# Running the left-over rows of a fused attention and expert kernel as one stage of 256-row blocks

**Trace summary.** The page is one execution under the profiler, slowest core; times in us unless marked ns, Lnnn a source line. Parts: engine busy times, 40 slices in busy tenths (PEclk is TensorE's granted clock), DMA queues, the critical chain, the costliest instruction groups (busy, mean ns, idle before and its releaser), DMA issues. The chain is left out here.

```text
span 9431.7 us, 212875 instructions
## 1 busy us (share of the span) xinstructions
PE 8575.2 (91%) x73576; PEld 4834.2 (51%) x73576; DVE 6136.2 (65%) x11995; ACT 4553.3 (48%) x6962; POOL 3743.7 (40%) x4982
## 2 busy tenths in 40 slices
PE   4466669999999999999999999999999999899989
PEld 3333345555555555555555555555555555444457
DVE  7888887667767777677767766777777774222212
ACT  3466665555555555555555555555555554101001
POOL 0055554444444444444444444444444443111111
PEclk8656669999999999999999999999999999999999
DMA  9942135444445555444445544454455545444444
GB/s 366 340 180 98 57 97 144 144 135 145 138 137 147 147 142 147 142 136 143 141 138 147 147 142 141 137 144 140 139 146 146 146 141 146 148 152 164 157 160 172
DMA packets 455277, 1433.19 MB, mean 152 GB/s; under 512 B 90088, under 2 KB 110568, under 8 KB 454128
## 3 DMA queue, kind: packets, MB, share of 16 engines
q1 hardware_dynamic: 360240, 1132.12, 36.0%
q0 software_dynamic: 94016, 287.65, 12.8%
HBM read 1034.41 MB, written 408.21 MB: 153 GB/s over the span
## 5 line engine op out<-in xcount | busy, mean ns | idle before, releaser
L872 PE MATMUL e_y<-e_xt,e_w 128*128 128x512 f16 x14520 | 3519.6, 380 | 0.1
L958 ACT ACTIVATE a_p<-a_sc,a_escale 128x512 f32<-128x512 f32 x2048 | 1406.8, 687 | 2296.2 <-PE a_sc L705 2218.1
L1185 POOL TENSOR_TENSOR a_pl<-a_p,a_ph 128x512 f16<-128x512 f32 x1024 | 1283.5, 1254 | 2753.4 <-ACT a_ph L959 2753.4
L1351 DVE TENSOR_REDUCE a_nmax<-a_mx 128x2 f32<-128x512 f32 x2048 | 1403.9, 687 | 1111.5 <-PE a_mx L722 1099.7
L872 PEld LDWEIGHTS e_y<-e_xt,e_w 128*128 128x128 f16 x14520 | 1373.5, 98 | 1368.9 <-issue 13.9
L893 PE MATMUL e_y<-e_w,e_yt 128*128 128x512 f16 x7480 | 1863.2, 379 | 41.2 <-DVE e_yt L1514 41.2
L959 ACT ACTIVATE a_ph<-a_sc,a_escale 128x512 f16<-128x512 f32 x2048 | 1395.5, 681 | 0.0
L705 PE MATMUL a_sc<-a_qs,a_ks 128*128 128x512 f16 x2048 | 837.6, 409 | 294.8 <-ACT a_ph L959 269.0
L893 PEld LDWEIGHTS e_y<-e_w,e_yt 128*128 128x128 f16 x7480 | 695.3, 97 | 697.7 <-issue 65.0
L722 PE MATMUL a_mx<-a_ks,a_qs 96*128 96x256 f16 x4096 | 853.1, 292 | 106.8 <-DVE a_nmax L1351 105.2
L1365 DVE COPY a_qs<-a_tr 64x1024 f16<-64x1024 f16 (+1 forms) x1024 | 702.6, 686 | 178.7 <-issue 64.1
(11 more groups left out here) (238 smaller groups left out, 11570.7 us busy)
## 6 DMA issues: line engine op xcount, KB each, us to landing
e_w<-w_parts SPq DMA_DIRECT2D x935, 512.0 KB, 3.4
f_w<-w_parts SPq DMA_DIRECT2D x153, 512.0 KB, 5.0
w_parts<-w_parts SPq DMA_DIRECT2D x136, 512.0 KB, 4.6
h_w<-w_parts SPq DMA_DIRECT2D x136, 512.0 KB, 5.9
a_x<-in_x SPq DMA_DIRECT2D x64, 1024.0 KB, 4.9
a_xres<-in_x SPq DMA_DIRECT2D x64, 1024.0 KB, 7.8
out<-a_xres SPq DMA_DIRECT2D x64, 1024.0 KB, 7.7
xn_parts<-a_xhl SPq DMA_DIRECT2D x64, 1024.0 KB, 9.7
```

Of the source, the lines that this page charges most:

```text
L872: last = pe.matmul(Y[:, bank, :], w1r[:, t % RING, h, pw, :], xT[:, px, h, :], start=r == 0, stop=r == 3 * HT - 1)
L958: act.activation(PF[:, q, :], SC[:, :], ACT.Exp, scale=escale[:, sp_:sp_ + 1])
L1185: pool.tensor_tensor(PL[:, kv % 2, q // 2, q % 2, :], PF[:, q, :], PH[:, kv % 2, q // 2, q % 2, :], ALU.subtract).then_inc(n["p_low"], 1)
L1351: dve.reduce_max(nmax[:, half, kv * G + 2 * gp:kv * G + 2 * gp + 2], MX[:, q % 2, :, :], AX.X, negate=True).then_inc(n["maxed"], 1)
```

**Starting point.**

- median of 3 runs: 9437.08 us (9429.67 to 9439.09)
- profiled execution: 9433.45 us
- its span, first to last instruction: 9431.7 us
- mean granted TensorE clock: 0.944
- busy share: TensorE matmuls, weight loads, VectorE, ScalarE, GpSimd: 91%, 51%, 65%, 48%, 40%
- HBM read and written: 1034 MB and 408 MB

**Computes.**

```python
x = x + xattn(layernorm(x), ctx_512, ctx_512)          # 32 query heads on 8 key/value heads
xf = layernorm(x).reshape(-1, 1024)                     # 16384 tokens
topk_vals, topk_idx = top_k(xf @ router_w.T, 2)         # 8 experts, 2 per token
w = softmax(topk_vals)
gate, up = split(x_sorted @ w1[e].T)                    # 2 x 704 columns
y = (silu(gate) * up) @ w2[e].T                         # back to 1024
x = x + sum over the two experts of w * y
```

**Modification.** The two tables become one. `schedule` rounds every expert's count up to blocks of 256 and lays them all out in `table`; the pairs and the cap on the 512-row table go. `run_experts` runs once, as stage `h` with 256 rows per block. The table has (4608 - 8) // 256 + 8 = 25 blocks, which is enough for any split of the rows over the experts. `run_experts`, `lay_out` and the mixed loop are not touched.

```diff
-def schedule(nc, next_slot, taken, table, half_table, capacity):
+def schedule(nc, next_slot, taken, table, size, capacity):
...
-    n_blocks, n_halves = table.shape[1], half_table.shape[1]
-    n_most = max(n_blocks, n_halves)
+    n_most = table.shape[1]
...
-            step(dve.tensor_scalar(count_i[:, :], count[:, :], float(BLOCK // 2 - 1), None, ALU.add))
-            step(dve.tensor_single_scalar(halves_i[:, :], count_i[:, :], (BLOCK // 2).bit_length() - 1,
+            step(dve.tensor_scalar(count_i[:, :], count[:, :], float(size - 1), None, ALU.add))
+            step(dve.tensor_single_scalar(blocks_i[:, :], count_i[:, :], size.bit_length() - 1,
                                           ALU.arith_shift_right))
-            step(dve.tensor_single_scalar(pairs_i[:, :], halves_i[:, :], 1, ALU.arith_shift_right))
-            step(dve.tensor_copy(halves[:, :], halves_i[:, :]))
-            step(dve.tensor_copy(pairs[:, :], pairs_i[:, :]))
-            lay_out(table, n_blocks, BLOCK, pairs, first)
-            step(dve.tensor_scalar(capped[:, :], ends[:, :], float(n_blocks), None, ALU.min))
-            step(dve.tensor_tensor(placed[:, :], capped[:, 1:E + 1], capped[:, 0:E], ALU.subtract))
-            step(dve.scalar_tensor_tensor(out=left[:, :], in0=placed[:, :], scalar=-2.0, in1=halves[:, :],
-                                          op0=ALU.mult, op1=ALU.add))
-            step(dve.scalar_tensor_tensor(out=first_left[:, :], in0=placed[:, :], scalar=float(BLOCK),
-                                          in1=first[:, :], op0=ALU.mult, op1=ALU.add))
-            lay_out(half_table, n_halves, BLOCK // 2, left, first_left)
+            step(dve.tensor_copy(blocks[:, :], blocks_i[:, :]))
+            lay_out(table, n_most, size, blocks, first)
...
-    most_halves = (rest - E) // (BLOCK // 2) + E
-    n_blocks = (most_halves - (E - 1)) // 2
-    n_halves = max(E, most_halves - 2 * n_blocks)
+    size = BLOCK // 2
+    n_blocks = (rest - E) // size + E
...
-        schedule(nc, next_slot, taken, table, half_table, capacity)
-        run_experts(nc, "f", BLOCK, out_rows, xn_parts, slots, table, w1_parts, w2_parts, scales, ident16, T, E)
-        run_experts(nc, "h", BLOCK // 2, out_rows, xn_parts, slots, half_table, w1_parts, w2_parts, scales,
-                    ident16, T, E)
+        schedule(nc, next_slot, taken, table, size, capacity)
+        run_experts(nc, "h", size, out_rows, xn_parts, slots, table, w1_parts, w2_parts, scales, ident16, T, E)
```

More of the change, by code:

```diff
@@ L1614, in schedule @@
         count_i = sb("s_count_i", [P, E], I32)
[L1615 to L1622, removed]
+        blocks_i = sb("s_blocks_i", [P, E], I32)
+        blocks = sb("s_blocks", [P, E], F32)
         ends = sb("s_ends", [P, E + 1], F32)
@@ L2036, in attention_and_experts @@
         table = sb("table", [P, n_blocks, 2], I32)
-        half_table = sb("half_table", [P, n_halves, 2], I32)
         make_constants(nc, ident, ident16, strict, ones16, expert_order, tok, next_slot, taken, capacity)
```

**Estimate beforehand.** TensorE's products and its waits at stage starts and once per block bound the kernel; scheduling -4.3, stage start -6.6, body -1214.3 + 1143.9, stalls +23.9 sum to -57.4 us, giving 9378 us, range 9358 to 9402.

**Effect.** Run time went down by 0.54%.

The changed kernel takes 9387.08 us, median of 4 runs (9384.13 to 9387.67), against 9438.08 us before: a ratio of 0.9946, 95% interval 0.9932 to 0.9959, so it is faster by more than the 0.2% that can be told.

A forecast was written before the change was run, and what follows sets the result against it.

The forecast's parts named there:

- Scheduling: Steps ahead of the stage: second layout, cap and pairs removed, remaining layout grows to 200 elements; net -4.3 us.
- the stage start: First memset to first product: one start left, of the 256-row stage's kind, 13 to 14 us; net -6.6 us.
- The first block: First block of the one stage: 58.57 us, holding once the long stall behind an index load issued after sixteen weight loads.
- unstalled blocks: The 23 blocks between the first and last: 45.29 us each without stalls, 1041.67 us together.
- Stalls put in: TensorE's waits at up to 24 block boundaries, behind VectorE's `gate`: 23.9 us together, bounds 7 and 47.
- the 15 full blocks: Boundaries after full blocks: stall of 1.42 us each, from 1.10 to 1.97, together 21.3 us.
- The end of the free time: Point after a block's start, 12.33 us, beyond which a later `gate` stalls TensorE.
- the 8 partial blocks: Boundaries after blocks not full: 0.29 us each, the old nearly empty blocks' mean; 2.6 us for nine boundaries.
- the signs that the prediction named against itself: Transposes waiting on `xg`, granted clock under 1.00 after the first block, stalls far from 24 us, or over 15 full blocks.
- The first rival: Block boundaries: full rows don't lengthen the wait, all 24 cost 0.29 us each, about 9361 us; chance 0.09.
- The second: Rival: full blocks become DMA-bound, transposes wait for x gathers; about 9399 us at 251 GB/s, 9515 at 216; chance 0.09.
- The third: Rival: each full boundary's longer stall also costs 2.72 us of TensorE clock, 41 us, about 9419 us; chance 0.04.

The follow-up runs named there:

- two_stages: The changed kernel with its 25 blocks run in two stages of 18 and 7 blocks, both of 256 rows: 9428.75 us, 0.9993 of the kernel before.

**Why the prediction was right.**

The mechanism held step by step, and one term was too small.

Rows were read rightly. The bytes of the two old stages gave 15 full, 8 partial and 2 empty blocks, and that is what the new stage has. That the old small stage's blocks were nearly empty, and so couldn't stand for the new ones' waits, was the reading that mattered most: they would have given 0.29 us a boundary, and the mean is now 33.8 / 24 = 1.41.

Scheduling and the stage start came out within 0.3 us each. The first block took 57.62 us (58.57 forecast), unstalled blocks 45.28, the last 43.66 (43.66).

The term that was mis-sized is "Stalls put in": 23.9 us forecast, 33.8 measured, inside the forecast's own bounds of 7 and 47. These 9.9 us, less the 0.95 by which the first block came out shorter than forecast, account to 0.2 us for the 8.8 by which the stage missed (-37.7 for -46.5). The parts, from the periods of the blocks less 45.285:

- After the 15 full blocks 27.7 us in place of 21.3. `gate` came at 13.91 us on average (13.13 to 14.74), for which the 512-row stage's 13.75 stood well: 0.16 us each, 2.3 in all. The end of the free time was taken as 12.33 us from a listed stall of 1.16 us, while that block's period in the earlier trace rows, 9152.09 - 9105.49 = 46.60, exceeds 45.29 by 1.31, which puts the end at 13.49 - 1.31 = 12.18: another 0.15 each, 2.3. The twelfth block's clock took 1.67. Together that is 6.3 of the 6.4.
- After the 8 partial blocks 6.1 us, 0.77 each, in place of 0.29. They hold 13 to 78 rows per tile, 48 on average, more than the old stage's blocks. After 13 rows nothing was lost, after 30 to 78 rows 0.26 to 1.57 us, not in the order of the rows.

So two of the signs that the prediction named against itself showed in part: waits after partial blocks were not near nothing, and the clock was under 1.00 once after the first block, 0.97 in the twelfth's stretch. Neither changes the path that sets the time.

The first rival, that full rows don't lengthen the wait, is refuted by the trace and, as its own cause, by the run without rows. The second, DMA-bound blocks, is refuted by the run with `gate` moved: a full block at 266 GB/s, above the 239 at which it would have decided, without a wait in the block. The third, the clock, happened once in 24 boundaries and cost 1.67 us of the 41 it was priced at; after all other boundary stalls, up to 2.41 us, the remaining 144 matmuls took 15.88 us. By the Trainium skill, TensorE: Matmul & The Clock Gate, "Why this matters for your kernels", thin matmuls make the clock go back and forth unless they are looped contiguously or padded. In this trace the stage of 25 thin blocks ran at granted clock 1.00 in the eighth block, 0.97 in the twelfth's stretch and 0.88 in the first's: the clock fell only after a stall, and no such swing shows in a block without one.

So the profile's 46.4 us are made of the gap between the stages, 30.7 (two_stages puts it back), one block of 256 less, 43.7 (a last one, without transposes, since one stage has one such block in place of two), the first block's shorter stall, 0.95, the lighter start, 6.4, scheduling, 4.2, and 0.5 behind the last product; against them stand the boundaries, 33.8 less the old stage's 2.65, that is 31.2, the narrower products, 6.5 (18 blocks of 45.285 us less 1.6 for the last's transposes, against 807.0), and the 2.3 us ahead of the stage. That leaves 46.4, to a rounding. The 2.3 us are little more than the 1.8 by which the changed kernel's own two profiles differ there.

**What to carry to other kernels.**

When a stage's blocks are made smaller, the free time between a block's start and its first dependent product shrinks with them, and a chain that was hidden (here scatter, index load, `gate`) comes to the front: measure how late that chain is in the large blocks and compare it with the free time of the small ones. A wait whose result is used late in the block shouldn't stand first in an in-order engine's program; moving it by some lines was worth 44 us here, nearly as much as the change. And before a stage's timing is taken over for more work, see from its bytes how full its blocks are.

**What the runs showed of the hardware that wasn't expected.**

A scatter's landing depended on the loads issued beside it more than on its own bytes: 128 rows, 0.52 MB, landed in 3.9 to 4.1 us beside an eighth of the w2 loads and in 8.3 to 9.7 beside all of them; a scatter without rows still took 7.0 to 7.6 us beside all of them in the run without rows, and 2.1 to 2.2 as the first of a block's two, ahead of them.

Short stalls and the clock don't go by length alone: a stall of 2.11 us was followed by 144 matmuls in 17.55 us and one of 2.41 us by 144 in 15.88 (the twelfth and the eighth block, which run the same products). Over all profiles of 256-row stages here, the 13 boundary stalls of 2.11 to 3.23 us split: five, at 2.11, 2.14, 2.70, 2.84 and 3.07 us, cost 1.4 to 1.7 us of clock and the other eight, the longest of them 3.23, nothing. In the second profile of the changed kernel the clock fell once too, in the fifth block.

The part of the program ahead of the stage, with the same instructions but for the layout's length and, without rows, one of its steps, ended up to 16 us apart between these kernels' profiles (first product at 8185.5 to 8201.9 in the runs with one stage of narrow blocks), so differences of a few microseconds are better read within the stage than from whole times.
